# A transformer block on one core: two heads of shifted scores and one exponential per step

## The chip, the cores and the metric

One core of one Trainium2 chip runs the whole program. The metric is device time in microseconds (us), median over several runs. PE is TensorE (PEld its weight loads), DVE VectorE, ACT ScalarE, POOL GpSimd, SP SyncE, which here only issues DMAs.

## The reference

For 16 batches of 256 positions and 128 features: an adaptive layer norm, attention with 16 heads of 8 features (rotary positions, softmax), a gated residual; then a second adaptive layer norm, a three-layer network with weights of plus or minus one, and another gated residual.

```
h = _layernorm(x) * (1 + ca) + sa
q, k, v = h @ w_q.T, h @ w_k.T, h @ w_v.T          # 16 heads of 8
q, k = rope(q), rope(k)
att = softmax(einsum('bqhd,bkhd->bhqk', q, k) / sqrt(8))
x = x + ga * (einsum('bhqk,bkhd->bqhd', att, v).reshape(b, s, 128) @ w_o.T)
h = _layernorm(x) * (1 + cb) + sb
x = x + gb * (s2 * (relu2(s1 * (relu2(s0 * ([h, -h] @ k0)) @ k1)) @ k2))
```

The gates ga and gb are kept at least 0.25 away from zero; relu2 is 2 * relu.

## The kernel before, in words

Each head's q and k are split into three bf16 parts and stacked so that one matmul of 64 rows gives the exact product. Two heads (one step) use the two halves of the 128 rows: head 2s has rows 0 to 63, head 2s+1 rows 64 to 127. ST holds these stacks for four batches in a ring. A batch has STEPS = 8 steps.

Scores are computed twice. The first pass (`scores_for_max`, L1164) writes both heads of a step to two PSUM banks of S1, and DVE takes the maximum of every row (`maxima`, L898). The negated maxima are split by POOL (`split_max`, L490 to L496), turned by PE (`turn_max`, L1192), copied by ACT (L713, MROW) and written by a DMA as an extra row of the stack (L322). The second pass (`shifted_scores`, L1176) then gives scores less the maximum, transposed; ACT takes the exponential (`exps`, L691) into PT, and PE weighs the values with it (`weigh_values`, L1210), four heads (a quad) at a time.

PSUM has eight banks: S1 takes four (two steps of two heads), S2 two (one bank of [128, 2 tiles, 256] for each of two heads), OT one, P one. In the second pass head h writes bank h % 2 of S2, and waits until the exponential of head h-2 has been read:

```
wait(pe, exp_ready, b.count(HEADS, h - 1))
...
act.activation(PT[:, h % (2 * QUAD), :, :], S2[h % 2][:, :, :], ACT.Exp)
```

Every engine runs its own program, written by hand and held together by semaphores; the order on each engine is fixed. `iteration(b)` exists for every engine. On PE, step s of batch b issues `shifted_scores(b, 2s)`, the four first-pass matmuls of the step four further on (rows 64 to 127 first, then 0 to 63; LEAD = 4, so steps 0 to 3 work for the later half of batch b+1 and steps 4 to 7 for the first half of batch b+2), and `shifted_scores(b, 2s+1)`. These eight matmuls are called a burst below. Then follow, by step: 0 the q and k projection of batch b+3 (L1138); 1 the last quad of batch b-1; 2 `turn_y` (L1227); 3 quad 0 and `turn_y_back` (L1233); 4 the v projection (L1151); 5 quad 1 and `turn_max`; 6 the output projection (L1243); 7 quad 2. On ACT, step s issues two exponentials and then one copy: step 1 OT (L696), 3 YT (L701), 4 V (L683), 5 MROW (L713), 6 ATT (L706), 7 `modulate` (L664). DVE has a maximum in every step, and the rotary multiplication (L890) in step 0.

Batches 0 and 9 to 15 are written out, batches 1 to 8 are a loop of two turns over four. In the last two batches the layers of the network begin on PE, and after batch 15 PE, ACT and DVE run the rest of the network for eight groups.

POOL's iteration b: `gate_weights(b-1)` (L503, WO times the gate row GA), the layer norm of batches ahead (L436 to L447), `split_max(b+1)`, in batch 9 `signs()` (nine small instructions, L575 to L588), `rotate_and_split(b+3)` (L453 to L469) which makes the parts that SP's DMAs stack (L317), and `add_attention` (L508). SP's iteration b: clear the max rows (L327), swap (L333), rows of the norm (L343, L338, L348), `max_rows(b+1)` (L322), a piece of the gates in batches 0 and 1 (`load_gates`, L360), `whole_stack(b+3)` (L317, six DMAs). GATE_PIECES = [0, 4, 16] cuts the gate rows, 64 KB of GA for each batch, into two loads.

## Time and profile before

| | us |
|---|---|
| median of 3 runs | 352.35 |
| the runs | 350.65, 352.35, 355.91 |
| the profiled execution | 351.31 |
| its span | 349.4 |
| PE busy | 316.3 (91%) |
| DVE busy | 267.6 (77%) |
| ACT busy | 225.7 (65%) |
| POOL busy | 200.1 (57%) |
| DVE maxima, L898, 128 | 153.1 |
| ACT exponentials, L691, 256 | 139.5 |

The profiled execution took 1.9 us more than its span, and lies 1.0 us under the median. Up to about 38 us the first batches are prepared; batches 0 to 15 run from there to 251 us; the rest is the network. Matmuls of different row halves overlap, so the lengths of single matmuls do not add up; the starts tell more.

### The profile page before, as it was taken

The numbers are of one execution on the slowest core, as the hardware profiler recorded it, in microseconds if no ns is written. First come the engines' busy times: TensorE is split into PE (matmuls) and PEld (weight loads), VectorE is DVE, ScalarE is ACT, GpSimd is POOL, SyncE is SP. The second block draws the span as 40 slices with busy tenths as digits, with TensorE's granted clock in tenths as the row PEclk, the third lists the DMA queues.
The fourth block names the chain that finished last, engine by engine and source line by source line (L and its number), as shares of the span: only waits on it lengthen the run. The fifth ranks groups of instructions, "written<-read, shape, count | busy, mean of one in ns | idle before, by whom it ended". The sixth has DMA issues, their size and how long they took to land.

```text
span 349.4 us, 8615 instructions
## 1 busy us (share of the span) xinstructions
PE 316.3 (91%) x2849; PEld 196.7 (56%) x2849; DVE 267.6 (77%) x448; ACT 225.7 (65%) x450; POOL 200.1 (57%) x318
## 2 busy tenths in 40 slices
PE   2854799899999999999979999999989999999994
PEld 2731345455555555555545554445567888888882
DVE  3879879899999999999968998865356677667442
ACT  3260477788888888887967888877535555464531
POOL 4577784967977977977976859961122033113100
PEclk9985579999999999999999999999999999999999
DMA  6974236755545545545345323000000000000000
GB/s 181 297 143 118 59 85 160 203 125 130 134 114 134 132 108 130 136 104 135 92 122 129 86 61 93 9 8 3 2 0 32 30 0 30 30 7 23 30 32 31
DMA packets 44862, 30.37 MB, mean 87 GB/s; under 512 B 6032, under 2 KB 42784, under 8 KB 44832
## 3 DMA queue, kind: packets, MB, share of 16 engines
q1 hardware_dynamic: 44384, 29.71, 33.5%
q10 hardware_dynamic: 448, 0.27, 0.4%
q8 instruction: 17, 0.28, 0.3%
q14 instruction: 13, 0.11, 0.1%
HBM read 9.84 MB, written 2.30 MB: 35 GB/s over the span
## 4 chain that ended last, share of the span: by engine, by line
PE 67%; DMA 7%; POOL 7%; DVE 6%; issue 6%; ACT 4%; SPq 2%; ACTq 0%; DVEq 0%; POOLq 0%
PE OT L1210 14%; PE S L1176 10%; PE S L1330 8%; PE S L1329 8%; PE S L1164 5%; DVE NMAX L898 4%; PE P L1138 3%; DMA ST<-QKP 3%; DMA ST<-MROW 2%; PE P L1227 2%; PE P L1151 2%; PE P L1339 2%; PE P L1243 2%; ACT OTS L696 2%; PE P L1340 2%
## 5 line engine op out<-in xcount | busy, mean ns | idle before, releaser
L898 DVE TENSOR_REDUCE NMAX<-S 128x4 f32<-128x1024 f32 x128 | 153.1, 1217 | 20.1 <-PE S L1164 18.7
L691 ACT ACTIVATE PT<-S 128x512 f32<-128x512 f32 x256 | 139.5, 600 | 26.4 <-PE S L1176 24.1
L1176 PE MATMUL S<-ST 64*128 64x256 bf16 x512 | 85.6, 278 | 4.7 <-DMA ST<-MROW 2.7
L1164 PE MATMUL S<-ST 64*128 64x256 bf16 x512 | 77.5, 287 | 9.6 <-DVE NMAX L898 6.1
L1210 PE MATMUL OT<-PT,VS 128*32 128x256 f32 x1024 | 69.4, 389 | 0.2 <-ACT PT L691 0.2
L989 DVE SCALAR_TENSOR_TENSOR LO<-S,HI 128x512 fp32r<-128x512 f32 x64 | 41.9, 687 | 31.3 <-ACT HI L754 30.4
L1176 PEld LDWEIGHTS S<-ST 64*128 64x128 bf16 x512 | 33.4, 95 | 41.0 <-ACT PT L691 21.3
L754 ACT ACTIVATE HI<-S 128x512 fp32r<-128x512 f32 x56 | 30.8, 605 | 33.0 <-PE S L1330 31.0
L1329 PE MATMUL S<-HI,W 128*128 128x512 f32 x128 | 51.6, 403 | 0.4 <-DVE LO L989 0.4
L1330 PE MATMUL S<-LO,W 128*128 128x512 f32 x128 | 50.7, 396 | 0.0
L1164 PEld LDWEIGHTS S<-ST 64*128 64x128 bf16 x512 | 36.1, 96 | 17.1 <-DVE NMAX L898 9.0
L1210 PEld LDWEIGHTS OT<-PT,VS 128*32 128x32 f32 x1024 | 26.9, 110 | 25.2 <-issue 13.5
L557 POOL TENSOR_TENSOR FHLO<-FH,FHHI 128x512 fp32r<-128x512 f32 x8 | 10.3, 1288 | 53.2 <-DVE FHHI L976 53.2
L1329 PEld LDWEIGHTS S<-HI,W 128*128 128x128 f32 x128 | 24.1, 188 | 6.3 <-DVE LO L989 0.6
L1330 PEld LDWEIGHTS S<-LO,W 128*128 128x128 f32 x128 | 24.1, 188 | 5.4
L508 POOL TENSOR_TENSOR X<-ATT,X 128x256 f32 (+1 forms) x16 | 11.7, 731 | 17.2 <-ACT ATT L706 17.2
L480 POOL TENSOR_TENSOR QKP<-QK,QKP 128x512 bf16<-128x512 f32 x16 | 18.6, 1160 | 2.3
L490 POOL TENSOR_TENSOR NPART<-NMAX,NZERO 128x32 bf16<-128x32 f32 x16 | 4.0, 251 | 27.4 <-DVE NMAX L898 27.4
L469 POOL TENSOR_TENSOR QKP<-REST,QKP 128x512 bf16<-128x512 f32 x15 | 17.3, 1156 | 1.2
L453 POOL TENSOR_TENSOR QK<-TURNED,SWAPPED 128x512 f32<-128x512 f32 x13 | 16.6, 1277 | 1.7 <-DMA SWAPPED<-TURNED 1.7
L466 POOL TENSOR_TENSOR REST<-QK,QKP 128x512 f32<-128x512 f32 x15 | 17.4, 1157 | 0.0
L713 ACT ACTIVATE MROW<-P 128x256 bf16<-128x256 bf16 x16 | 6.1, 384 | 16.2 <-PE P L1192 16.2
(131 smaller groups left out, 471.1 us busy)
## 6 DMA issues: line engine op xcount, KB each, us to landing
ST<-QKP SPq DMA_DIRECT2D x94, 128.0 KB, 2.6
SWAPPED<-TURNED SPq DMA_DIRECT2D x52, 64.0 KB, 2.0
LNB<-ln_rows SPq DMA_DIRECT2D x12, 256.0 KB, 3.1
out<-OUT SPq DMA_DIRECT2D x8, 256.0 KB, 2.1
XT<-in_x_t SPq DMA_DIRECT2D x12, 128.0 KB, 2.2
X<-in_x SPq DMA_DIRECT2D x1, 1024.0 KB, 8.7
ST<-MROW SPq DMA_DIRECT2D x16, 64.0 KB, 2.0
ST<-NOROW SPq DMA_DIRECT2D x12, 64.0 KB, 2.5
```

The lines of the kernel that those rows point to most:

```text
L466: pool.tensor_tensor(REST[:, :, :], QK[:, :, :], QKP[b.pair][:, :, 0, :], ALU.subtract).then_inc(rest_ready, 1)
L469: pool.tensor_tensor(QKP[b.pair][:, :, 2, :], REST[:, :, :], QKP[b.pair][:, :, 1, :], ALU.subtract).then_inc(part3, 1)
L480: pool.tensor_tensor(QKP[b.pair][:, :, 1, :], QK[:, :, :], QKP[b.pair][:, :, 0, :], ALU.subtract).then_inc(part2, 1)
L691: act.activation(PT[:, h % (2 * QUAD), :, :], S2[h % 2][:, :, :], ACT.Exp).then_inc(exp_ready, 1)
L754: act.activation(HI[layer][:, kb, :], layer_bank(g, layer, kb), ACT.Relu).then_inc(hi_ready, 1)
L898: dve.tensor_reduce(NMAX[:, b.pair, :, :, j].rearrange("p t a -> p a t"), S1[j % 2][:, :, :, :], AX.X, ALU.max, negate=True).then_inc(max_ ...
L989: dve.scalar_tensor_tensor(LO[layer][:, kb, :], layer_bank(g, layer, kb), 0.0, HI[layer][:, kb, :].bitcast(f32), ALU.max, ALU.subtract).th ...
L1164: ins = pe.matmul(S1[j % 2][:, a, t, :], rows[:, 0, t * LANES:(t + 1) * LANES], rows[:, 1, :], start=True, stop=True)
L1176: ins = pe.matmul(S2[h % 2][:, t, :], rows[:, 1, t * LANES:(t + 1) * LANES], rows[:, 0, :], start=True, stop=True)
L1210: ins = pe.matmul(OT[BLOCK * c:BLOCK * c + BLOCK, 0 if packed else 1, :], value_block(b.slot, quad, t, c), PT[:, h % (2 * QUAD), t, :], st ...
L1329: pe.matmul(layer_bank(g, 1, f), w, HI[0][:, kb, :], start=(kb == 0), stop=False)
L1330: ins = pe.matmul(layer_bank(g, 1, f), w, LO[0][:, kb, :], start=False, stop=(kb == BLOCKS - 1))
```

## The change

S2 becomes one tensor over the same two banks. `shifted_scores(b, s)` writes both heads of a step, after one wait for the exponential of the step before, and ACT reads both banks with one exponential of 1024 columns. All counts of `s2_ready` and `exp_ready` go by steps. In a burst the four shifted matmuls now stand together ahead of the four of the first pass, in which rows 0 to 63 come first. `signs()` moves on POOL from behind `split_max` to behind `normalise_turned`, and `gate_weights` behind both. The gate rows come in three pieces, of 2, 6 and 8 batches; the second and third are issued in batches 1 and 2, behind the stack's DMAs.

```diff
-GATE_PIECES = [0, 4, BATCHES]
+GATE_PIECES = [0, 2, 8, BATCHES]
...
-        S2 = [ps(f"S2{n}", [LANES, TILES, SEQ]) for n in range(2)]
+        S2 = ps("S2", [LANES, 2, TILES, SEQ])
...
-                if b.known < 2:
-                    load_gates(b.known)
+                if b.known == 0:
+                    load_gates(0)
                 if prep.exists():
                     whole_stack(prep)
+                if b.known in (1, 2):
+                    load_gates(b.known)
...
-                if tail.exists():
-                    gate_weights(tail)
                 if later.exists():
                     normalising_rows(later)
                 if ahead.exists():
                     normalise_turned(ahead)
+                if b.known == SIGNS:
+                    signs()
+                if tail.exists():
+                    gate_weights(tail)
...
                 if following.exists():
                     split_max(following)
-                if b.known == SIGNS:
-                    signs()
...
-            def exps(b, h):
-                wait(act, s2_ready, b.count(HEADS, h + 1))
-                if h % QUAD == 0:
-                    wait(act, pv_ready, b.count(4, h // QUAD - 1))
-                act.activation(PT[:, h % (2 * QUAD), :, :], S2[h % 2][:, :, :], ACT.Exp).then_inc(exp_ready, 1)
+            def exps(b, s):
+                wait(act, s2_ready, b.count(STEPS, s + 1))
+                if s % (QUAD // 2) == 0:
+                    wait(act, pv_ready, b.count(QUADS, 2 * s // QUAD - 1))
+                at = 2 * s % (2 * QUAD)
+                act.activation(PT[:, at:at + 2, :, :].rearrange("p h t q -> p (h t q)"),
+                               S2[:, :, :, :].rearrange("p h t q -> p (h t q)"), ACT.Exp).then_inc(exp_ready, 1)
...
-            def shifted_scores(b, h):
-
-                base, n = HALF * (h % 2), h // 2
-                if h == 0:
+            def shifted_scores(b, s):
+
+                if s == 0:
                     wait(pe, mrows_ready[b.slot], b.in_slot(16))
-                wait(pe, exp_ready, b.count(HEADS, h - 1))
-                rows = ST[b.slot][base:base + HALF, n, :, :]
-                for t in range(TILES):
-                    ins = pe.matmul(S2[h % 2][:, t, :], rows[:, 1, t * LANES:(t + 1) * LANES], rows[:, 0, :],
-                                    start=True, stop=True)
+                wait(pe, exp_ready, b.count(STEPS, s))
+                for half in range(2):
+                    rows = ST[b.slot][HALF * half:HALF * half + HALF, s, :, :]
+                    for t in range(TILES):
+                        ins = pe.matmul(S2[:, half, t, :], rows[:, 1, t * LANES:(t + 1) * LANES], rows[:, 0, :],
+                                        start=True, stop=True)
                 ins.then_inc(s2_ready, 1)
```

On PE, step 0 of an iteration of the kernel before (L1176 the shifted scores, L1164 the first pass, L1138 the projections, L90 register work for waits):

```order
L1176 MATMUL S<-ST 128x256 x2
L90 REGISTER_ALU
L1164 MATMUL S<-ST 128x256 x4
L90 REGISTER_ALU
L1176 MATMUL S<-ST 128x256 x2
L90 REGISTER_ALU
L1138 MATMUL P<-HT,WQ 128x256
L1138 MATMUL P<-HT,WK 128x256
```

and of the changed kernel, where the shifted scores are L1180, the first pass L1168 and the projections L1142:

```order
L1180 MATMUL S<-ST 128x256 x4
L90 REGISTER_ALU
L1168 MATMUL S<-ST 128x256 x4
L90 ISA
L1142 MATMUL P<-HT,WQ 128x256
L1142 MATMUL P<-HT,WK 128x256
```

The second pair of shifted matmuls has moved from the end of the burst to its head.

On POOL, the iteration of batch 9 before (NPART is the split of the maxima, MOD the first row of `signs`):

```order
L503 TENSOR_TENSOR WOG<-WO,GA 128x128
L436 TENSOR_TENSOR VAR<-MEANVAR,CONST 128x2
L438 TENSOR_TENSOR MEANVAR<-VAR,CONST 128x2
L444 TENSOR_TENSOR CENT<-XT,LNB 128x256
L447 TENSOR_TENSOR XN<-CENT,LNB 128x256
L490 TENSOR_TENSOR NPART<-NMAX,NZERO 128x4x8
L492 TENSOR_TENSOR NREST<-NMAX,NPART 128x32
L494 TENSOR_TENSOR NPART<-NREST,NZERO 128x4x8
L496 TENSOR_TENSOR NPART<-NREST,NPART 128x4x8
L575 TENSOR_SCALAR MOD<-MOD 128x16
L576 TENSOR_SCALAR SIGN<-SCALE 128x2
```

and from the last instruction of `signs` on in the changed kernel:

```order
L590 TENSOR_SCALAR MOD<-MOD,SIZE 128x16
L505 TENSOR_TENSOR WOG<-WO,GA 128x128
L492 TENSOR_TENSOR NPART<-NMAX,NZERO 128x4x8
L494 TENSOR_TENSOR NREST<-NMAX,NPART 128x32
L496 TENSOR_TENSOR NPART<-NREST,NZERO 128x4x8
L498 TENSOR_TENSOR NPART<-NREST,NPART 128x4x8
L455 TENSOR_TENSOR QK<-TURNED,SWAPPED 128x512
```

The signs now stand ahead of the wait for the maxima, and the rotation (QK) follows the split directly.

On SP, the issues of batch 1 before, from the max rows on:

```order
L322 DMA ST<-MROW 16x8x256
L360 DMA GA<-gate_rows 128x1536
L317 DMA ST<-QKP 16x16x256 x5
L317 DMA ST<-QKP 16x8x512
L327 DMA ST<-NOROW 16x8x256
L333 DMA SWAPPED<-TURNED 32x2x256 x4
```

and now:

```order
L322 DMA ST<-MROW 16x8x256
L317 DMA ST<-QKP 16x16x256 x5
L317 DMA ST<-QKP 16x8x512
L360 DMA GA<-gate_rows 128x768
L327 DMA ST<-NOROW 16x8x256
L333 DMA SWAPPED<-TURNED 32x2x256 x4
```

The piece of the gates has half the size and stands behind the stack, ahead of the clearing and the swap; one of 128x1024 stands at the same place in batch 2.

## Rows read from the trace of the kernel before

**Rows 1.** The page's granted clock of PE, in 40 slices of the span, tenths of full
```profile
PEclk9985579999999999999999999999999999999999
```

**Rows 2.** Busy time of one loop iteration: us, busy us (x instructions) by engine, PEclk, DMA, GB/s
```profile
130.62:143.38 12.76, 12.57 (x153) 6.97 (x150) 11.82 (x17) 10.76 (x23) 10.28 (x16) 1.00 0.51 125
```

**Rows 3.** Timeline of PE, iteration of batch 7: start us, us, engine line op
```profile
130.62 0.28 PE L1176 MATMUL S<-ST 64*128 64x256 bf16 x1
...
130.85 0.27 PE L1176 MATMUL S<-ST 64*128 64x256 bf16 x1
...
131.16 0.70 PE L1138 MATMUL P<-HT,WQ 128*128 128x256 f32 x2
...
132.22 0.28 PE L1176 MATMUL S<-ST 64*128 64x256 bf16 x1
...
133.77 0.28 PE L1176 MATMUL S<-ST 64*128 64x256 bf16 x1
...
135.14 0.28 PE L1176 MATMUL S<-ST 64*128 64x256 bf16 x1
...
137.23 0.28 PE L1176 MATMUL S<-ST 64*128 64x256 bf16 x1
...
138.41 0.28 PE L1176 MATMUL S<-ST 64*128 64x256 bf16 x1
...
138.87 0.39 PE L1176 MATMUL S<-ST 64*128 64x256 bf16 x2
...
140.41 0.28 PE L1176 MATMUL S<-ST 64*128 64x256 bf16 x1
...
141.66 0.28 PE L1176 MATMUL S<-ST 64*128 64x256 bf16 x1
```

**Rows 4.** Timeline of ACT, same iteration; in brackets idle before, and its releaser
```profile
132.65 1.09 ACT L691 ACTIVATE PT<-S 128x512 f32<-128x512 f32 x2 [0.44 <-PE S L1176]
133.90 0.60 ACT L696 ACTIVATE OTS<-OT 128x512 f32<-128x512 f32 x1 [0.17 <-PE OT L1210]
134.40 2.26 ACT L691 ACTIVATE PT<-S 128x512 f32<-128x512 f32 x4
...
137.73 1.08 ACT L691 ACTIVATE PT<-S 128x512 f32<-128x512 f32 x2
```

**Rows 5.** Groups of ACT by shape: line, op, tiles, shapes, count, busy us, mean ns
```profile
L691 ACT ACTIVATE PT<-S 128x512 f32<-128x512 f32 x256 | 139.5, 600 | 26.4 <-PE S L1176 24.1
...
L785 ACT ACTIVATE ST<-ONE 128x1024 f32<-128x1024 f32 x6 | 6.0, 1044 | 0.0
```

**Rows 6.** Waits of PE between 60 and 235 us: us in total, times, longest
```profile
PE S L1164 <- DMA ST<-QKP: 2.2, 1, 2.2
PE S L1176 <- DMA ST<-MROW: 1.4, 2, 0.9
```

**Rows 7.** Chain of waits in time order: start us, us, what
```profile
44.74 1.87 PE OT L1210 x16
...
63.28 3.23 DMA ST<-MROW
...
135.92 1.00 PE OT L1210 x16
```

**Rows 8.** Timeline of POOL, iteration of batch 9
```profile
163.43 0.25 POOL L490 TENSOR_TENSOR NPART<-NMAX,NZERO 128x32 bf16<-128x32 f32 x1 [1.87 <-DVE NMAX L898]
...
164.62 0.27 POOL L575 TENSOR_SCALAR MOD<-MOD 128x16 f32<-128x16 f32 x1
...
166.80 0.34 POOL L588 TENSOR_SCALAR MOD<-MOD,SIZE 128x16 f32<-128x16 f32 x1
```

**Rows 9.** Timeline of PE, steps 1 to 3 of batch 0
```profile
42.05 0.39 PE L1176 MATMUL S<-ST 64*128 64x256 bf16 x1 [0.26 <-ACT PT L691]
...
43.34 0.39 PE L1176 MATMUL S<-ST 64*128 64x256 bf16 x1 [0.20 <-ACT PT L691]
```

**Rows 10.** Timeline of ACT, the same steps
```profile
43.98 1.08 ACT L691 ACTIVATE PT<-S 128x512 f32<-128x512 f32 x2 [0.21 <-PE S L1176]
```

More of the change, by code:

```diff
@@ L190, in adaln_block @@
         S1_BANKS = [S1[n][:, a, :, :].rearrange("p t k -> p (t k)") for n in range(2) for a in range(2)]
-        S2_BANKS = [S2[n][:, :, :].rearrange("p t k -> p (t k)") for n in range(2)]
+        S2_BANKS = [S2[:, n, :, :].rearrange("p t k -> p (t k)") for n in range(2)]
         MOD_PSUM = S1_BANKS[3]
@@ L228, in adaln_block @@
         gates_turned, grows_copied, wog_ready = sem("gates_turned"), sem("grows_copied"), sem("wog_ready")
-        grows_stored, ga_loaded = sem("grows_stored"), [sem(f"ga_loaded{n}") for n in range(2)]
+        grows_stored, ga_loaded = sem("grows_stored"), [sem(f"ga_loaded{n}") for n in range(3)]
         fw_ready = sem("fw_ready")
@@ L324, in clear_max_rows @@
             def clear_max_rows(b):
-                wait(sp, s2_ready, b.count(HEADS, -(RING - 1) * HEADS))
+                wait(sp, s2_ready, b.count(STEPS, -(RING - 1) * STEPS))
                 sp.dma_start(slot_rows(b, MAX_SLOT)[:, :, 0, :], NOROW[:, :]).then_inc(stack_ready[b.slot], 16)
@@ L475, in first_part @@
                     wait(pool, stack_ready[before.slot], stacked(before))
-                wait(pool, s2_ready, b.count(HEADS, -(RING - 1) * HEADS))
+                wait(pool, s2_ready, b.count(STEPS, -(RING - 1) * STEPS))
                 rotated(b, QKP[b.pair][:, :, 0, :]).then_inc(part1, 1)
@@ L631, in _ @@
                 for j in range(RING):
-                    if j == RING - 1:
+                    if j == GATE_PIECES[1]:
                         pool.wait_ge(ga_loaded[1], 16)
                     iteration(Batch(turn, 1 + j))
+            pool.wait_ge(ga_loaded[2], 16)
             for b in range(9, BATCHES):
@@ L717, in iteration @@
                 for s in range(STEPS):
-                    exps(b, 2 * s)
-                    exps(b, 2 * s + 1)
+                    exps(b, s)
                     if tail.exists():
@@ L1157, in scores_for_max @@
                 base = HALF * a
-                if j == 0 and a == 1:
+                if j == 0 and a == 0:
                     wait(pe, stack_ready[b.slot], stacked(b))
-                if a == 1:
+                if a == 0:
                     wait(pe, max_ready, b.count(STEPS, j - 1))
@@ L1196, in weigh_values @@
             def weigh_values(b, quad):
-                wait(pe, exp_ready, b.count(HEADS, QUAD * quad + QUAD))
+                wait(pe, exp_ready, b.count(STEPS, (QUAD * quad + QUAD) // 2))
                 if b.early():
@@ L1256, in iteration @@
                     m, j = b.plus(1 + (s + LEAD) // STEPS), (s + LEAD) % STEPS
-                    shifted_scores(b, 2 * s)
+                    shifted_scores(b, s)
                     if m.exists():
-                        scores_for_max(m, j, 1)
-                        scores_for_max(m, j, 0)
-                    shifted_scores(b, 2 * s + 1)
+                        for a in range(2):
+                            scores_for_max(m, j, a)
                     if prep.exists() and s == PE_AT["qk"]:
@@ L1383, in first_pass @@
                 for j in pairs:
-                    for a in (1, 0):
+                    for a in range(2):
                         scores_for_max(Batch(0, n), j, a)
@@ L1407, in _ @@
             f_layer1(0, 3)
-            pe.wait_ge(exp_ready, HEADS * BATCHES)
+            pe.wait_ge(exp_ready, STEPS * BATCHES)
             f_layer0(1, (0,))
```

## The prediction

> **What bounds the kernel now.** I read the page first, then the busy time of single loop iterations, then the timelines of PE and ACT over the eight steps of one iteration, and last the waits and the chain.
>
> The table of one iteration (batch 7, from the start of one batch's shifted scores to the next) is 12.76 us long, with PE busy for 12.57, DVE 11.82, ACT 10.76 and POOL 10.28 [rows 2]. PE sets the pace, DVE is close behind, ACT has two microseconds to spare. So whatever shortens ACT alone buys nothing, and whatever makes PE wait costs directly. That is the main thing to see, since this change is a trade of ACT's time against PE's freedom.
>
> The timeline of PE gives the start of each burst [rows 3]: 130.62, 132.22, 133.77, 135.14, 137.23, 138.41, 140.41, 141.66, and 143.38 for the next batch [rows 2]. The eight steps are 1.60, 1.55, 1.37, 2.09, 1.18, 2.00, 1.25 and 1.72 us long. A clean burst takes 0.54: its pairs of matmuls start at 0, 0.12, 0.23 and 0.34, and the next work starts at 131.16. In step 5 the second head's pair starts at 138.87, 0.46 behind the start of the burst, where 130.85 - 130.62 = 0.23 is clean: it waits 0.23 for the exponential of two heads before. The same wait is 0.16 in steps 3 and 7.
>
> The step of ACT: the exponentials of a burst start 0.43 after it (132.65 against 132.22), two of them take 1.09, and the first reads only the first pair [rows 3, 4]. One exponential of 512 columns takes 0.60 [rows 5]. In batch 0, at a lower clock, the exponentials start 0.64 after the burst (43.98 against 43.34) [rows 9, 10].
>
> One more number is needed, the time from the end of an exponential to the matmul that waits for it. In step 5 the pair at 138.87 waits for the second exponential of step 4, which began at 137.73 as one of two that take 1.08 together, so ended at 138.81 [rows 3, 4]. The release takes 0.06.
>
> **Part 1: one pair of banks.** Before, the burst of step s+1 could begin once the first exponential of step s was done, and its last pair once the second was. Now nothing of the burst can begin until the one wide exponential is over, and everything on PE behind it waits too, the first-pass matmuls that feed DVE included. So a step can't be shorter than
>
> (burst to exponential) + (wide exponential) + (release).
>
> The first is 0.43 as before: now all four shifted matmuls come in the first two pairs, which start at 0 and 0.12, just as the first head's two did. In the loop it is 0.50 where the step is even, behind a copy (137.73 against 137.23), and 0.63 in step 2, where the OT copy, released by PE's last quad, stands ahead (134.40 against 133.77) [rows 3, 4]. The release is 0.06.
>
> The wide exponential isn't in this trace. Its nearest row is the only ACT instruction of 1024 columns, 1.044 us; the bounds are 0.60, the one-bank exponential, and 1.20, two of them end to end [rows 5]. I take 1.04, which is 0.05 less than the present pair.
>
> That makes 1.53 in general, 1.60 in steps 0, 4 and 6, and 1.73 in step 2. Against this stands PE's own work in the step, which I take from the present length less the wait inside the burst, for those waits go: a single wait is left, at its head. Step by step, the larger one:
>
> - 0: PE 1.60, ACT 1.60: 1.60, no change
> - 1: PE 1.55: no change
> - 2: 1.37 becomes 1.73, +0.36
> - 3: PE 2.09 - 0.16 = 1.93, -0.16
> - 4: 1.18 becomes 1.60, +0.42
> - 5: PE 2.00 - 0.23 = 1.77, -0.23
> - 6: 1.25 becomes 1.60, +0.35
> - 7: PE 1.72 - 0.16 = 1.56, -0.16
>
> The sum is +0.58 an iteration. For batches 1 to 12, twelve iterations, +7.0. Queued behind the new wait on PE are the first-pass matmuls and then the step's projection or quad: in steps 2, 4 and 6 of the old order they start up to 0.4 later, and DVE, which waits for the first pass, gets its scores as much later. DVE has 12.76 - 11.82 = 0.94 of idle and the iteration grows to 13.34, so DVE doesn't become the bound.
>
> Batch 0 runs partly at a lower granted clock, slices of 5 in tenths [rows 1]. Its steps 1 and 2 are 1.29 long (42.05 to 43.34) and become 0.64 + 1.04 + 0.06 = 1.74 [rows 9, 10]: +0.9 for both. Its other steps I set at +0.1 together. The last three batches have no q and k projection in step 0 and network layers in others; I have no clean row for each and estimate +0.3 a batch, half of 0.58, bounds 0 and 0.6: +0.9.
>
> **Part 2: the signs.** In batch 9 they take 164.62 to 167.09 or so, about 2.5 us, between the split and the rotation of batch 12, while just ahead POOL was idle for 1.87, waiting for the maxima [rows 8]. This delay comes out as PE's one wait for a stack DMA, 2.2 us, in the next iteration [rows 6]. Now the signs fill that idle time; 2.5 - 1.9 = 0.6 of delay remains, which the 0.58 of growth of the iteration and the present margin of the stack cover. Gain 2.2. What is late next: the row of maxima, which is behind the same split and has that 0.6 too; its copy on ACT stands in step 5, over 3 us behind the maxima, so nothing.
>
> **Part 3: the gates.** The row of maxima of batch 2 took 3.23 to land [rows 7], while the load of 768 KB of gates was issued right behind it. PE waited 0.9 for it, and 0.5 more in the iteration behind the signs: 1.4 together [rows 6]. Now this row is issued with no gates near. Gain 1.4. The pieces of 384 and 512 KB now stand ahead of the swap; the issue delays SP's next ones, and the swapped rows may land a microsecond late, an estimate from the 3.23 above, of which about a third is delay. POOL then waits up to 1 us twice; the stack's margin hides it. I take 0, bounds 0 and 1.5.
>
> **The sum.** 7.0 + 1.0 + 0.9 - 2.2 - 1.4 = +5.3. Execution 351.3 becomes 356.6; the median lies 1.0 above the profiled execution, so 352.35 + 5.3 = 357.6. About 2% (345.3 and 359.4) is what a measurement of this kernel can tell from no change.
>
> **A rule against the change.** A lower clock is seen here early, when PE has been waiting for the preparation, and not later, through waits of up to 2.2 us [rows 1, 6]. The Trainium skill, "TensorE: Matmul & The Clock Gate", section "A second HAM failure mode: psum-queue depth-cycling", says that a kernel which cycles through PSUM banks can leave PE idle briefly but so often that its clock falls again and again. By that page the new short waits, three an iteration, could do harm beyond their length; the trace so far doesn't show it. It is rival C.
>
> The same page, section "HAM oscillation — how this bites in real kernels", tells of a kernel where double-buffered PSUM gave no further gain. By that rule losing it would cost nothing, which is rival E.
>
> **Rivals.**
>
> A, the forecast: 357.6. Chance 0.60, own range 354 to 360.5.
>
> B, the stalls stay. The single-buffer cost is as forecast, but the gates ahead of the swap, or the signs ahead of the split, bring the same DMA waits elsewhere: 357.6 + 3.6 = 361.2. For it: POOL has only 12.76 - 10.28 = 2.5 us an iteration. Against: the iteration grows. Chance 0.13.
>
> C, the clock falls in one or more iterations. A quad takes 1.87 at the low level against 1.00 at the high one [rows 7], +0.9 for each of four, and eight bursts +0.4 each by the ratio of 0.64 to 0.43: some 7 us for one iteration, 365. Chance 0.05.
>
> D, the wide exponential takes 1.20: 0.16 more in steps 0, 2, 4 and 6 and about 0.13 in 1 and 7, +0.9 for twelve iterations and the rest in proportion: 357.6 + 12 = 370. Against: the fixed part of an instruction is paid once. Chance 0.04.
>
> E, the single buffer costs nothing. If PE waits elsewhere for as long already, only the gains of parts 2 and 3 remain: 352.35 - 3.6 = 348.8. Against: steps 4 and 6 are 0.3 us shorter than ACT's loop. Chance 0.11.
>
> F, faster: the wide exponential is so short that the loop is never the limit. It decides below 1.18 - 0.50 - 0.06 = 0.62 us. Then the waits inside the bursts vanish, 0.16 + 0.23 + 0.16 = 0.55 an iteration, twelve times 6.6: 352.35 - 6.6 - 3.6 = 342.2. For it: the bound of 0.60 alone. Against: the row of 1.044. Chance 0.07.
>
> **How the numbers follow.** Faster is F, 0.07. Slower is B, C and D, 0.22, and the upper part of A, 0.09: 0.31. The rest, 0.62, is within 2%. The range 348 to 362.5 takes in A, B and most of E and leaves out F, C and D, 0.16, and the lower part of E.
>
> **What would show it.** Right: iterations of 13.2 to 13.4 us; bursts of steps 4 and 6 that start 1.60 after the one before, released by ACT; ACT rows of 1024 columns near 1.04; steps 3 and 5 shorter than now; no wait of PE for the stack's DMA in batch 10 and none of 0.9 for the row of maxima in batch 2. Wrong: iterations still of 12.8 (E or F), a granted clock below 1.00 past batch 0 (C), or new waits for SWAPPED on POOL that reach PE (B).

## The result and the profile after

The changed kernel takes 357.19 us in the median of four runs (355.75 to 359.07), the kernel before 351.5 beside it. The ratio is 1.0188, with a 95% interval of 1.0146 to 1.0229. The forecast was 357.6 in a range of 348 to 362.5. The likeliest case came, but not through every term of its sum: one gain of the sum didn't come at all, another was for the most part already contained in the cost beside it, and the clock in batch 0 adds a cost that the sum hadn't. That the two absolute times lie within 0.4 is in part luck, since the forecast started from a median of 352.35 where 351.5 was measured: by the ratio the change costs 6.6 us, not 5.3.

The profiled execution took 359.07, its span 357.3 against 349.4. This is one of the longer runs, so the 7.9 us between the two spans are more than the 5.7 between the medians.

First the iterations. Each number is the time from the first shifted matmul of one batch to that of the next, in us; the first is the start of batch 0, the last what follows the start of batch 15. This table is worked out from the timelines of PE.

```
               start   b0    b1    b2    b3    b4    b5    b6    b7    b8    b9   b10   b11   b12   b13   b14   rest
before         37.78 15.03 13.82 12.86 12.76 12.76 12.84 12.76 12.76 12.76 12.60 15.57 12.60 12.61 12.73 13.53 113.60
after          38.24 16.65 14.64 13.35 13.35 13.29 13.37 13.35 13.35 13.35 14.06 13.19 13.19 13.19 13.16 13.78 113.75
```

A loop iteration is 13.35 instead of 12.76, one of the written-out batches 13.19 instead of 12.60: +0.59, where the forecast was +0.58. Before, batches 1, 2, 5 and 10 stand above this clean length, by 4.2 in all; after, batches 1 and 9 do, by 2.1. The difference between the spans is then 12 x 0.59 = 7.1, less 4.2, plus 2.1, plus 1.6 in batch 0, 0.8 in batches 13, 14 and the rest, and 0.5 ahead of batch 0: 7.9.

The table of stretches shows batch 7 and batch 10 of the kernel after (busy time and instructions of each engine, then the granted clock).

```profile
core 0: us, PE busy (x) PEld busy (x) DVE busy (x) ACT busy (x) POOL busy (x), PEclk, DMA share, GB/s
136.23:149.58 13.35, 12.27 (x149) 6.69 (x149) 11.98 (x17) 10.50 (x15) 10.28 (x16) 1.00 0.49 119
176.99:190.18 13.19, 12.27 (x148) 6.70 (x149) 11.13 (x12) 10.06 (x14) 9.47 (x15) 1.00 0.45 116
```

Beside [rows 2], ACT has 0.26 less work in an iteration and PE 0.30 less counted, and yet the iteration is longer: PE is now busy for 12.27 of 13.35, so it stands idle for 1.08. DVE with 11.98 isn't the bound either. No engine is full. What sets the pace is a loop through two engines. It is seen in the timelines of PE and of ACT over batch 7, which answer to [rows 3, 4].

```profile
start us, us, engine line op out<-in xcount [idle before <-releaser]
136.23 0.40 PE L1180 MATMUL S<-ST 64*128 64x256 bf16 x4
...
139.39 0.40 PE L1180 MATMUL S<-ST 64*128 64x256 bf16 x4
...
141.09 0.40 PE L1180 MATMUL S<-ST 64*128 64x256 bf16 x4 [0.26 <-ACT PT L695]
...
143.01 0.40 PE L1180 MATMUL S<-ST 64*128 64x256 bf16 x4
...
144.61 0.40 PE L1180 MATMUL S<-ST 64*128 64x256 bf16 x4 [0.34 <-ACT PT L695]
...
146.37 0.40 PE L1180 MATMUL S<-ST 64*128 64x256 bf16 x4
...
147.97 0.40 PE L1180 MATMUL S<-ST 64*128 64x256 bf16 x4 [0.28 <-ACT PT L695]
```

```profile
start us, us, engine line op out<-in xcount [idle before <-releaser]
138.28 1.02 ACT L695 ACTIVATE PT<-S 128x1024 f32<-128x1024 f32 x1 [0.52 <-PE S L1180]
...
140.01 1.02 ACT L695 ACTIVATE PT<-S 128x1024 f32<-128x1024 f32 x1
...
143.53 1.02 ACT L695 ACTIVATE PT<-S 128x1024 f32<-128x1024 f32 x1
```

Take step 4. Its burst starts at 143.01, its exponential at 143.53 (behind a copy, 0.52), takes 1.02 and ends at 144.55, and step 5's burst starts at 144.61, 0.06 later. That is the loop: 0.52 + 1.02 + 0.06 = 1.60. PE had finished its work of the step and stood for 0.34. Step 2 goes 139.39, 140.01, 141.03, 141.09: 0.62 + 1.02 + 0.06 = 1.70. The eight steps are 1.61, 1.55, 1.70, 1.92, 1.60, 1.76, 1.60 and 1.61.

The page has the wide exponential as one group, and the waits of PE between 60 and 240 us show what it costs and what else PE waited for (in total, times, longest).

```profile
L695 ACT ACTIVATE PT<-S 128x1024 f32<-128x1024 f32 x128 | 131.0, 1023 | 40.2 <-PE S L1180 39.1
```

```profile
engine line waited for: us in total, times, longest us
PE S L1180 <- ACT PT L695: 13.1, 43, 0.9
PE P L1231 <- ACT OTS L701: 2.3, 13, 0.3
PE S L1180 <- DMA ST<-MROW: 2.1, 2, 1.2
```

Beside [rows 6]: the wait of 2.2 for the stack's parts, behind the signs, is gone. The waits for the row of maxima are not, they have grown from 1.4 to 2.1. The first of them is in the chain of waits, at the same place as in [rows 7]:

```profile
65.31 0.39 ACT MROW L718
65.70 0.02 issue
65.72 3.70 DMA ST<-MROW
69.41 0.12 issue
69.53 0.40 PE S L1180 x4
```

This row took 3.23 to land before, with a load of 768 KB of gates behind it. Now no gates are near, and it takes 3.70.

The clock, last. From batch 1 on it is never below full while PE works, as before. But batch 0 itself runs longer at the lower of the two levels, a granted clock of 0.50 (1.2 GHz). The windows of before and of after from the first shifted matmul on to the rise of the clock:

```profile
37.80:47.50 9.70, 9.24 (x61) 4.14 (x61) 7.04 (x12) 4.80 (x10) 6.67 (x21) 0.50 0.30 83
```

```profile
38.20:50.20 12.00, 10.56 (x69) 5.19 (x71) 8.50 (x13) 5.40 (x7) 8.04 (x22) 0.50 0.30 88
```

In both of these executions the low stretch is one of the longest seen. The other traces show something else. In e3_wide, e10_wide_signs, e11_all_again and e7_two_exps below, all with the single pair of banks, the clock rises early in batch 0 and then falls a second time, for 3.4 us. None of the six traces with two single banks has this. Here are, for e3_wide, the stretch from the rise to the fall and the low stretch that follows, and for e8_signs_again, with two single banks, the time behind its rise, where the clock stays up:

```profile
41.94:45.35 3.41, 1.72 (x25) 0.86 (x25) 3.23 (x5) 2.42 (x3) 1.71 (x3) 1.00 0.41 116
45.35:48.76 3.41, 3.41 (x27) 1.69 (x24) 1.67 (x2) 1.75 (x3) 2.22 (x6) 0.50 0.42 105
```

```profile
43.08:46.50 3.42, 3.11 (x39) 1.54 (x36) 2.99 (x5) 2.63 (x6) 1.94 (x4) 1.00 0.43 95
```

Between the rise and the fall PE was busy for 1.72 us in e3_wide: it waited twice, 1.7 in all, for the wide exponential. In e8_signs_again it was busy for 3.11 in the same time. The waits go with the fall but don't settle it alone: e5_code_shift, also with the wide exponential, has PE busy for 1.88 there, and its clock stayed up. Batch 0 took 14.51 in it, against 15.42 to 15.79 with the second fall.

### The profile page after: what moved, and what is told of

Read it like the earlier page. It is cut to its first block, busy times and chain, and to the rows that moved or that the text cites. A ratio compares the mean times of both kernels' runs of the same rounds, so it can differ in the third digit from the quotient of the medians.

```text
span 357.3 us, 8319 instructions
## 1 busy us (share of the span) xinstructions
PE 312.3 (87%) x2849; PEld 193.3 (54%) x2849; DVE 270.0 (76%) x448; ACT 220.6 (62%) x322; POOL 199.8 (56%) x318
## 4 chain that ended last, share of the span: by engine, by line
PE 66%; ACT 14%; issue 7%; DVE 5%; DMA 4%; SPq 1%; POOL 1%; ACTq 1%; DVEq 0%; POOLq 0%
PE OT L1214 17%; ACT PT L695 13%; PE S L1180 12%; PE S L1332 8%; PE S L1333 8%; PE S L1168 5%; PE P L1142 4%; DMA ST<-MROW 3%; DVE NMAX L902 2%; PE P L1342 2%; PE P L1343 2%; PE S L1319 2%; PE S L1320 2%; DMA X<-in_x 2%; PE P L1237 2%
## 5 line engine op out<-in xcount | busy, mean ns | idle before, releaser
L695 ACT ACTIVATE PT<-S 128x1024 f32<-128x1024 f32 x128 | 131.0, 1023 | 40.2 <-PE S L1180 39.1
L1180 PE MATMUL S<-ST 64*128 64x256 bf16 x512 | 51.8, 280 | 19.1 <-ACT PT L695 15.4
L1168 PE MATMUL S<-ST 64*128 64x256 bf16 x512 | 52.6, 285 | 6.7 <-DVE NMAX L902 6.6
L1180 PEld LDWEIGHTS S<-ST 64*128 64x128 bf16 x512 | 15.3, 94 | 55.3 <-ACT PT L695 38.8
L1214 PEld LDWEIGHTS OT<-PT,VS 128*32 128x32 f32 x1024 | 26.9, 110 | 25.2 <-issue 13.8
L1168 PEld LDWEIGHTS S<-ST 64*128 64x128 bf16 x512 | 25.8, 97 | 13.3 <-DVE NMAX L902 9.3
L455 POOL TENSOR_TENSOR QKP<-TURNED,SWAPPED 128x512 bf16<-128x512 f32 x13 | 16.5, 1269 | 0.0
```

What stands on the lines that cost most here:

```text
L455: return pool.tensor_tensor(dst, TURNED[:, :, 0:SEQ], SWAPPED[:, :, :], ALU.subtract)
L695: act.activation(PT[:, at:at + 2, :, :].rearrange("p h t q -> p (h t q)"), S2[:, :, :, :].rearrange("p h t q -> p (h t q)"), ACT.Exp).then ...
L1168: ins = pe.matmul(S1[j % 2][:, a, t, :], rows[:, 0, t * LANES:(t + 1) * LANES], rows[:, 1, :], start=True, stop=True)
L1180: ins = pe.matmul(S2[:, half, t, :], rows[:, 1, t * LANES:(t + 1) * LANES], rows[:, 0, :], start=True, stop=True)
L1214: ins = pe.matmul(OT[BLOCK * c:BLOCK * c + BLOCK, 0 if packed else 1, :], value_block(b.slot, quad, t, c), PT[:, h % (2 * QUAD), t, :], st ...
```

## The experiments

Ratios are against the kernel before on the same chip. "Wide" is a kernel with the single pair of banks and the exponential of 1024 columns.

### One part at a time

e1_signs moves the signs and the gate weights in the kernel before, on POOL, and nothing else:

```diff
 def iteration(b):                      # POOL
-    if tail.exists():
-        gate_weights(tail)
     ...
         normalise_turned(ahead)
+    if b.known == SIGNS:
+        signs()
+    if tail.exists():
+        gate_weights(tail)
     ...
         split_max(following)
-    if b.known == SIGNS:
-        signs()
```

> The kernel before with the signs and the gate weights moved on POOL, nothing else. Theory: the 3.0 us by which the iteration of batch 10 was longer than its neighbours (15.57 against 12.60) go, so 348.5 against 351.5, ratio 0.991; one wait for a row of maxima may stay. Rival (the stall only moves into the next wait, for the row of maxima): ratio 0.998 to 1.002.

Measured: 349.18 us (348.34 to 352.51), 0.9948 [0.9908, 0.9987]. Batch 10 fell from 15.57 to 12.99, 2.6 of it. So the wait behind the signs was real, and the move takes it away. The ratio fell little more than half as far as expected (0.991). A possible reason: the profiled execution had another stall, in batch 2, which took 17.53. One trace can't tell how many runs had it. The chain of waits through it:

```profile
66.89 7.59 DMA ST<-QKP
...
74.61 0.40 PE S L1164 x4
...
76.83 1.86 PE OT L1210 x16
```

```profile
76.50:80.00 3.50, 3.50 (x33) 1.50 (x30) 1.93 (x4) 1.85 (x4) 3.36 (x4) 0.62 0.00 0
```

A stack's DMA took 7.59 while the 768 KB of gates, issued 4.5 ahead of it, landed after 9.05. PE stood for 3.0, and then the granted clock fell to 0.5 for 3.4 us: the quad took 1.86 against 1.00. Nothing of this was in the trace of before, nor in that of e8_signs_again, the same kernel. A smaller case is in e10_wide_signs below: there a stack's DMA, issued 4.7 behind the same 768 KB, took 5.54, and PE stood for 1.1.

e2_gates cuts and places the gates alone:

```diff
-GATE_PIECES = [0, 4, BATCHES]
+GATE_PIECES = [0, 2, 8, BATCHES]
...
-    if b.known < 2:
-        load_gates(b.known)
+    if b.known == 0:
+        load_gates(0)
     if prep.exists():
         whole_stack(prep)
+    if b.known in (1, 2):
+        load_gates(b.known)
```

> The kernel before with the three gate pieces in their new places, nothing else. Theory: the slow row of maxima at the end of batch 1 (3.2 us before, 3.7 us in the changed kernel, where no gates were in flight) lies on a load of PE's instructions that falls just behind it, and not on the gates: the row still takes 3 us or more, batch 1 stays at 13.8 us and the ratio is 1.000 within 0.002. Rival, the prediction's (the gates slow it): the row takes 2.05 us, batch 1 is 12.9 us, ratio 0.997.

Measured: 352.19 (350.45 to 354.97), 1.0016 [0.997, 1.0061]. The row of maxima of batch 2 did land in 2.10 instead of 3.23, and batch 1 fell to 12.85. But those of the three batches behind it took 2.92 to 2.93 instead of 2.05 to 2.12, and batches 2 to 4 grew to 13.36, 13.45 and 13.53. The expectation had the row at 3 us or more and batch 1 at 13.8, so on both it missed, and the trace gave the rival's numbers; only the ratio near 1.000 was right. This alone can't tell whether the gates' absence made the row fast: no packet of code began behind it in this trace either (the section on the row of maxima explains these packets). The gain of 1.0 in batch 1 was more than given back by batch 4.

e3_wide is the changed kernel with the signs and the gates as before.

```diff
 (against the changed kernel)
-GATE_PIECES = [0, 2, 8, BATCHES]
+GATE_PIECES = [0, 4, BATCHES]
...
-    if b.known == 0:
-        load_gates(0)
+    if b.known < 2:
+        load_gates(b.known)
...
+    if tail.exists():
+        gate_weights(tail)
     if later.exists():
...
-    if b.known == SIGNS:
-        signs()
-    if tail.exists():
-        gate_weights(tail)
...
         split_max(following)
+    if b.known == SIGNS:
+        signs()
```

> The kernel before with the shared pair of banks, the wide exponential and the new order of the burst, nothing else. Theory: an iteration of the loop is 13.35 us instead of 12.76, batches 1 to 12 lose 0.59 each, batch 0 some 1.5, the last three 0.8 together: 9 to 10 us, 361, ratio 1.027, less what the slower iteration takes off the stack's wait in batch 10 (0.5 to 1). Rival (part of the loss comes from the moved signs and gates): iteration 13.35 too, but ratio below 1.019, that of the changed kernel.

Measured: 358.64 (358.44 to 359.58), 1.0203 [1.0138, 1.0269], less than the 1.027 expected. The iterations are 13.35 and 13.19, as after. The one that tells something is batch 10, where the signs are in the way: 14.14. That is 0.95 over its neighbours, not 2.97 as in the kernel before. The signs delay POOL as much as ever: the rotation begins 10.96 behind the start of batch 9 in the kernel before and 11.00 behind it here. But PE, where it doesn't wait, asks for the stack 19.2 us behind that start in the narrow kernels (e8) and 20.2 in the wide ones (e5). The stack's last DMA also took 2.53 here and 3.99 before, in the execution that was profiled. Together the two take away the wait of 2.2 for the stack. In e2_gates, narrow and with that DMA at 2.53, PE waited 0.7 for the stack and then 2.3 for the row of maxima, so in the narrow kernel about 3 us are lost either way. The 0.95 that remain here are a wait for the row of maxima. SP's delayed queue issues it right behind the norm's rows:

```profile
184.97 0.32 SPq L348
185.28 0.04 issue
185.33 3.22 DMA ST<-MROW
```

### The two others of each pair

e10_wide_signs is the changed kernel with the gates as before, e11_all_again the changed kernel itself, in the same call.

```diff
 (e10, against the changed kernel)
-GATE_PIECES = [0, 2, 8, BATCHES]
+GATE_PIECES = [0, 4, BATCHES]
...
-    if b.known == 0:
-        load_gates(0)
+    if b.known < 2:
+        load_gates(b.known)
     if prep.exists():
         whole_stack(prep)
-    if b.known in (1, 2):
-        load_gates(b.known)
```

> The changed kernel with the gates in their old two pieces and old place; wide exponential and moved signs stay. Theory (the gates' place neither helps nor hurts where an iteration takes 13.35 us): within 0.003 of the full change measured beside it, batch 10 at 13.2 us, batch 4 at 13.3. Rival (the gates' move is a gain, as the prediction had it): 0.003 or more slower than the full change.

> The full change once more, beside the version without the moved gates. Theory: ratio to the kernel before 1.017 to 1.021, iteration 13.35. Rival (part of the first result was that chip's): outside of this.

Measured: 357.49 (356.43 to 358.27), 1.0189 [1.0162, 1.0216], and 358.19 (356.35 to 359.74), 1.0204 [1.0158, 1.0249]. Both expectations held, for the ratios and for the clean iterations. The gates' place makes no difference beside the wide exponential that can be told. Nor do the signs: with them moved or not (e10, e3) the ratio is 1.0189 or 1.0203, some 0.5 us, where e3's batch 10 allows 0.95. The stalls behind DMAs change place rather than go. e11 is the changed kernel unaltered, and its batches 1 and 9 are clean (13.48 and 13.19), but batches 3 and 10 are not (13.97 and 14.22); e10 stands in batches 2, 9 and 13. Between 52 and 240 us PE's waits for DMAs are 2.1 in after, 1.9 in e11, 2.7 in e10 and 2.6 in e3.

e6_moves joins the edits of e1 and e2, with the banks as before; e9_moves_again is the same kernel in five rounds, and e8_signs_again is e1 again, beside it.

```diff
 (e6 and e9: e1's edit on POOL and this; e8: e1's edit alone)
-GATE_PIECES = [0, 4, BATCHES]
+GATE_PIECES = [0, 2, 8, BATCHES]
...
+    if b.known in (1, 2):
+        load_gates(b.known)
```

> The kernel before with both moves, signs and gates, but two single banks and two exponentials as before. Theory: the iteration stays at 12.76, the stall of batch 10 goes (2.6 us as with the signs alone), and the 768 KB of gates can't delay the stack as it did in the profile with the signs alone (iteration of batch 2 17.5 us): 347.5 to 348.5, ratio 0.990 to 0.993, the fastest of all that compute everything. Rival (the gates' new place costs what the signs' gains): ratio 0.997 to 1.000.

> The kernel before with the signs moved, once more and next to the version with both moves. Theory: 2.6 us of stall in batch 10 are gone in every run, ratio 0.992 to 0.995, a gain clear of 1.0. Rival (the first measurement was luck): an interval that holds 1.0.

> The kernel before with both moves, on the same chip as the version with the signs alone. Theory (the slow rows of maxima come from code loads and from the norm's rows close ahead, not from the gates, so the gates' place gains nothing, and shifts the swap by an issue): within 0.003 of the version with the signs alone, on the slower side. Rival (the gates' load of 768 KB costs in some runs): faster than the signs alone by 0.003 or more.

Measured: e6 350.33 (348.86 to 352.49), 0.9994 [0.9958, 1.003]; e8 347.97 (346.01 to 353.8), 0.9896 [0.9864, 0.9928]; e9 349.72 (347.62 to 352.45), 0.9947 [0.9914, 0.998]. e6 was expected at 0.990 to 0.993 and e9 within 0.003 of e8; both missed, on the slower side. So the best kernel here is e8: the banks as before and only the signs moved. It is faster than the kernel before by 1%, and by the two ratios about 3% faster than the changed one. The new gates take something back from it. Measured beside each other, the medians lie 1.75 us apart; from the single runs that the ratios use I work out a difference of 1.7, with an interval of 0.7 to 2.7. The traces suggest where: a stall in batch 4 in both e6 and e9 (14.36 and 13.83), which e8 hasn't (12.76). SP's queue in e9 shows what goes with it:

```profile
101.04 0.33 SPq L348 DMA_DIRECT2D LNB<-ln_rows  x1
101.41 0.58 SPq L322 DMA_DIRECT2D ST<-MROW  x1
```

Here the rows of the norm (256 KB) are issued 0.37 ahead of the row of maxima, which then took 3.26. In e8 they are issued 1.27 ahead (100.62 and 101.89), and it took 2.19. The forecast's side effect of the gates, a POOL that waits for the swapped rows, is there too, in the waits of POOL from 50 to 120, of e9 and then of e8:

```profile
POOL QK L455 <- DMA SWAPPED<-TURNED: 2.0, 2, 1.0
```

```profile
POOL QK L453 <- DMA SWAPPED<-TURNED: 0.4, 1, 0.4
```

### What the wide exponential costs, and why

e4_half_exp shortens the loop by its exponential. It leaves out half of the exponentials, so its result is not that of the block; PE's work stays the same:

```diff
-act.activation(PT[:, at:at + 2, :, :]..., S2[:, :, :, :]..., ACT.Exp)
+act.activation(PT[:, at:at + 2, 0, :], S2[:, :, 0, :], ACT.Exp)
```

> The changed kernel with the exponential taken over only one tile of each head (512 columns out of the same two banks); the other half of PT is set to zero once at the start and stays so. Theory (the loop burst, exponential, release is what lengthens steps 2, 4 and 6): the loop falls to 0.44 + 0.60 + 0.06 = 1.10, no step is bound by it, an iteration is PE's own work: 1.61 + 1.55 + 1.37 + 1.92 + 1.19 + 1.76 + 1.25 + 1.55 = 12.2 us, and the time 357 - 12 x 1.15 = 343 or so, ratio to the kernel before 0.975. Rival (the new order of the burst, or the single wait at its head, costs by itself): iterations stay above 12.8 us, ratio above 1.0.

Measured: 344.46 (344.05 to 345.83), 0.9804 [0.974, 0.9869], where 343 and 0.975 were expected. The exponential takes 0.60, the step is no longer bound by it, and batches 7 and 8 fall from 13.35 to 12.30 and 12.32. In the waits of PE over the same batches as above, ACT's part shrinks from 13.1 to 1.0, and DMAs come up in its place:

```profile
PE S L1180 <- DMA ST<-MROW: 4.3, 7, 1.1
PE P L1231 <- ACT OTS L701: 2.7, 14, 0.4
PE S L1168 <- DMA ST<-QKP: 1.4, 2, 0.8
PE S L1180 <- ACT PT L696: 1.0, 2, 0.5
```

So one pair of banks costs nothing by itself. It costs because the loop through it is longer than PE's work in three of the eight steps (2, 4 and 6). With the loop cut short, even the 12.76 of the kernel before is beaten, since the waits inside its bursts (0.55 an iteration) are gone. This is the mechanism of rival F: it is right, and its condition, an exponential of 0.6 for two heads, is not met by the real kernel.

e7_two_exps lengthens the loop, by doing the same 1024 columns in two instructions:

```diff
-act.activation(PT[:, at:at + 2, :, :]..., S2[:, :, :, :]..., ACT.Exp).then_inc(exp_ready, 1)
+act.activation(PT[:, at, :, :], S2[:, 0, :, :], ACT.Exp)
+act.activation(PT[:, at + 1, :, :], S2[:, 1, :, :], ACT.Exp).then_inc(exp_ready, 1)
```

> The changed kernel, but ACT takes the shared pair of banks with two exponentials of 512 and tells PE after the second. Theory: the loop grows by what one wide instruction saves, 1.09 - 1.02 = 0.07, in steps 2, 4 and 6, and by about 0.05 in steps 0, 1 and 7, where the loop passes PE's own work (1.59 against 1.55, 1.67 against 1.61): iteration 13.7 us, 12 times 0.33 = 4 us more than the changed kernel, ratio to the kernel before 1.030. Rival (the width of the instruction does not matter, since PE hides it): iteration 13.35 and ratio 1.019.

Measured: 360.33 (358.52 to 361.04), 1.0262 [1.0186, 1.0339], iterations of 13.64, and PE's waits for ACT in the same stretch grow from 13.1 to 15.2:

```profile
PE S L1180 <- ACT PT L696: 15.2, 42, 1.0
```

ACT's timeline has the pair of step 4 in batch 7, whose burst starts at 142.60:

```profile
143.12 0.60 ACT L695 ACTIVATE PT<-S 128x512 f32<-128x512 f32 x1
143.62 0.59 ACT L696 ACTIVATE PT<-S 128x512 f32<-128x512 f32 x1
```

It takes 1.09 from 143.12 to 144.21, and the next burst starts at 144.26. That step is 1.66 long and step 6 too, where the wide exponential has 1.60 in both; step 7 grew by 0.06 as well, step 0 by 0.05 and steps 1 and 2 by 0.03 each. Expected were 13.7 and 1.030. Longer and shorter loop, both move the iteration as the sum of burst, exponential and release says.

### The row of maxima

Where do the 3.70 us come from, if not from the gates? In the trace of the kernel after, the window of this DMA holds another packet, of the instruction queue:

```profile
q1 hardware_dynamic: 287, 0.18, 34.3%
q8 instruction: 1, 0.02, 4.7%
issues: line engine op xcount, KB each, median us to landing
ST<-QKP SPq DMA_DIRECT2D x2, 128.0 KB, 3.4
ST<-MROW SPq DMA_DIRECT2D x1, 64.0 KB, 3.7
```

This is the window from 66 to 68. Such a packet, 16 KB of PE's code, comes every 7 to 15 us while PE runs code that it hasn't run yet: in the first turn of the loop (batches 1 to 4) and from batch 9 on. While the loop takes its second turn, from 110 to 153 us, no trace has one. In this case it comes at 66.8, 1.1 behind the issue of the row. The next slow one, 3.44, in batch 9, has the same, at 174.6 against 173.50. In the kernel before there was one as well, at 64.3 against 63.28: the blame that the forecast laid on the gates may belong to it.

e5_code_shift puts 60 more instructions (waits that are fulfilled already) at the head of PE's program, so that its code is cut into packets at other places:

```diff
     pe.wait_ge(eye_loaded, 16)
+    for _ in range(120):               # 60 instructions in the program
+        pe.wait_ge(eye_loaded, 16)
```

> The changed kernel with 60 wait instructions more at the very start of PE's program, while PE is idle anyway; all they do is to push PE's code along by 60 instructions. Theory (the slow rows of maxima of batches 1 and 9, 3.70 and 3.44 us instead of 2.05, meet a 16 KB load of PE's instructions that starts about 1.2 us behind them): the loads come about 3 us earlier against the work, both rows land in 2.1 us, and batch 1 and batch 9 take 13.4 and 13.2 us instead of 14.64 and 14.06: 2 us, ratio 0.994 of the changed kernel's, 1.013 to the kernel before. Rival (other traffic of the same place slows them, such as the norm's rows or X): both rows stay above 3 us and nothing changes.

Measured: 360.74 (359.24 to 363.96), 1.0312 [1.0225, 1.0398]. The two rows of maxima landed after 2.02 and 2.02, batch 1 took 13.38 instead of 14.64 and batch 9 13.19 instead of 14.06. The packets moved by 4.2 us against the work: the one of batch 1 comes 7.65 and not 11.88 behind that batch's start, the one of batch 9 7.40 and not 11.62. In the window of the first row no instruction packet stands:

```profile
q1 hardware_dynamic: 1371, 0.84, 55.6%
issues: line engine op xcount, KB each, median us to landing
ST<-QKP SPq DMA_DIRECT2D x6, 128.0 KB, 2.5
ST<-MROW SPq DMA_DIRECT2D x1, 64.0 KB, 2.0
```

The total went the other way: I had taken the 60 waits to lie in idle time of PE, and they didn't. Its first matmul starts at 10.81 and not at 5.54, and batch 0 at 41.56 and not at 38.24. So the time of this kernel says nothing for or against the theory. Its rows of maxima speak for it, but not alone: in e11, the changed kernel unaltered, the packets of the same two batches came 0.6 earlier and 1.5 later than in after, and there too both rows were faster, 2.54 and 2.02. A third one, with a packet 1.05 behind it, took 3.60. In e5 itself one more row, of batch 4, took 3.02, with the norm's rows issued 0.4 ahead of it.

A count over the eleven traces of before, after and e1 to e9 (176 such DMAs) puts both causes side by side. 54 of them took over 2.2 us. 17 of these had a packet of PE's code begin 0.2 to 1.2 us behind their issue, 27 the norm's rows issued at most 1.45 ahead and landing 1.9 or more behind the row's issue, and 8 a smaller packet of code (8 KB) 0.8 to 1.6 behind. The two left had the norm's rows 1.5 and 1.8 ahead. Of the 122 that landed in time, one had a large packet at 1.6, one the norm's rows, and nine a smaller packet, four at 0.6 and five at 1.6. These limits were drawn after looking, so they fit by construction. But e10 and e11 came later and bear them out: of their 32 rows nine took over 2.2, five with the first, two with the second and two with the third, and of the 23 others none had any within these limits. And the later in the row's flight the large packet begins, the longer the row took: 2.27 to 2.44 at 0.2 to 0.4, 2.53 to 2.75 at 0.5 to 0.6, 2.98 to 3.70 at 0.85 to 1.2.

The gates can be judged from this. In batch 0 a load of 128 or 256 KB stood 0.6 behind the row with neither of the first two near, and the row took 2.05 to 2.06 in all twelve cases; those loads are small. The load of 768 KB behind the row of batch 2 was never without company. Where a packet of code was near too, the row took 3.23 at 0.98, 3.10 at 0.88 and 2.53 at 0.48 (before, e3, e10). Rows with no gates near and such a packet at 0.97 to 0.98, 0.85 and 0.51 took 3.14 to 3.51, 2.98 and 2.54. The gates add nothing that can be seen; no kernel has the 768 KB alone behind a row.

## Why the prediction was right, and where not

**Part 1, the loop: right.** The burst to the exponential was 0.43, 0.50 behind a copy and 0.63 in step 2; measured 0.44, 0.52 and 0.62. The wide exponential was taken at 1.04, from the only row of 1024 columns [rows 5]; measured 1.02. The release of 0.06 is 0.06. Seven of the eight steps came within 0.03, step 7 within 0.05, and the iteration at 13.35 against 13.34. That it is the loop, and that it can be moved either way, is shown by e4 and e7.

**Part 1, batch 0: the loop right, the clock missing.** The steps 1 and 2 were forecast at 1.74 and came at 1.73 and 1.74. The batch grew by 1.6, not by 1.0. The rest goes with the clock: after, 12.0 us of the batch run at the lower level, before 9.7. An estimate of the price: e1_signs, with the narrow loop and 3.9 us at that level, took 13.36 and before took 15.03, so 0.29 for each such microsecond, 0.67 for the 2.3. How long the first stretch lasts changes from execution to execution (it ends between 40.4 and 50.2 in these traces), in either kernel. With 3.6 to 5.1 us of it in the batch the narrow kernels took 13.36 to 13.58 (e1, e2, e6, e8, e9), and e5, the one wide kernel with 4.1 us and no second fall, 14.51: the 1.0 of the forecast is there. The second fall comes on top, about 1 us more, in e3, e10 and e11. I had no term for it.

**The last three batches: nearly.** Forecast +0.9; batches 13, 14 and what follows grew by 0.83 in all, 0.43 of it in batch 13.

**Part 2, the signs: the term that was mis-sized.** The gain of 2.2 is there in the kernel before (2.6 in e1's batch 10, 1% in e8). But I added it to a part 1 that had already taken most of it. With the wide loop alone, signs and gates as before, the excess of batch 10 fell from 2.97 to 0.95 (e3): the later request of PE covers 1.0 of it, and for the rest the runs show no single cause. What was left for the move is at most 0.95; e11, with the signs moved, lost 1.02 in batch 10 to a slow row of maxima all the same. In the wide kernel the move leaves no delay at all for the split: it begins 7.32 behind the start of batch 9 with and without it (after, e3). The 0.6 that the forecast kept is seen only in the narrow one (7.86 in e1, 7.29 before). The prediction did name this cover, "the 0.58 of growth of the iteration and the present margin of the stack", and used it only for the 0.6 of delay that would remain after the move, not for the 2.2 that it claimed as a gain.

**Part 3, the gates: the step that failed.** "Now this row is issued with no gates near. Gain 1.4." PE waited 2.1 for the rows of maxima after the change, in two places, and e10 and e11 tell no difference. The gates had been blamed because they stood right behind the row in SP's queue; rows with 768 KB of gates behind them took no longer than rows without, at the same distance of a packet of code. And 0.5 of the 1.4 was the wait behind the signs, where no gates were near even in the kernel before. What falls together with a slow row is a packet of code behind it, or the rows of the norm close ahead. For the first there is the count, with e10 and e11 as a test of it, and e5, which moved the packets and whose two rows became fast, as they did by chance in e11. For the second there is the count and the stalls of e6 and e9, and no kernel that moved the norm's rows alone. So both causes are likely, and neither is shown by an experiment that leaves no other. The old place of the gates has a price of another kind, the stack's DMAs behind 768 KB in e1 and e10, in two of its five traces.

**The sum.** +5.3 was 7.0 + 1.0 + 0.9 - 2.2 - 1.4. By the runs it is 7.1 + 1.1 + 0.8 = 9.0 for the wide loop without the clock, less 2.0 that the stall behind the signs shrinks by, which makes 7.0 (e3: 1.0203, 7.1 of 351, with an interval of 4.8 to 9.4); less up to 0.95 for the signs; nothing for the gates; about 6, and about 1 more where the clock falls a second time. The three measurements of this kernel and of e10 lie at 1.0188, 1.0204 and 1.0189, 6.6 to 7.2 by the ratio. The median of 357.19 hides a little of it. By the ratios the forecast of +5.3 is 1.3 to 1.9 short. Of the 3.6 of gains, at most 1 comes from the moves that were to bring them and 2.0 come with the wide loop, so 0.7 is missing there; the rest is about what the clock costs in batch 0. So the total is close partly because a gain put down to the wrong part came all the same.

**The rivals.** C falls for the iterations that it was priced for: the clock stays at full level from batch 1 on, with 43 waits of up to 0.9 for ACT. In batch 0 it came in small: behind two waits of up to 0.9 or 1.0 for the exponential the clock fell for 3.4 us in e3, e7, e10 and e11. I estimate the price at about 1 us, from the batch 0 of e3, e10 and e11 (15.42 to 15.58) against that of e5 (14.51). The Trainium skill, "TensorE: Matmul & The Clock Gate", section "A second HAM failure mode: psum-queue depth-cycling", tells of a kernel where brief idling between groups of matmuls made the clock go down and up. In batch 0 this case's traces agree, by these four falls. In the loop they don't: three waits of 0.26 to 0.34 in each 13.35 us left the clock at full, while one wait of 3.0 in e1 was followed by a fall. D falls with the 1.02. E falls with e3; steps 4 and 6 were shorter than ACT's loop by 0.42 and 0.35, a little more than the 0.3 that the forecast set against it. Its rule, from the same page of the Trainium skill, section "HAM oscillation — how this bites in real kernels", held for a kernel with other limits; here giving up the second buffer costs 0.59 in 12.76. B came in part: the rows of maxima still stall, in batches 1 and 9, by 1.3 and 0.9, but the gates' place isn't the cause, since e5 and e11 have the new place too and neither of these two stalls. F falls with the 1.02 as well, and e4 shows that only this stands in its way.

## What to carry to other kernels

A buffer that two engines pass to and fro costs the whole loop through both of them, burst to start, instruction, release; compare that sum with each step's own work, not with the mean of the iteration, and a fused instruction pays only if it brings the sum under it. The gain from a stall need not add to a change that lengthens the iteration, since the longer iteration may already hide it: size each one in the kernel as it will be. A wait that the steady loop bears can cost more near the start, where the clock is still coming up: look at the granted clock batch by batch, in more than one execution. And a slow DMA isn't explained by what its own queue issued behind it until the packets of every queue at that moment have been looked at, the instruction queues too.

## What the hardware showed that I had not expected

- A DMA of 64 KB that normally lands in 2.0 to 2.1 us took 2.3 to 3.7 where a 16 KB packet of code for PE began 0.2 to 1.2 us behind its issue (22 of 22 in the thirteen traces). In no trace did one come from 110 to 153 us, while the loop of batches 1 to 8 took its second turn. 60 more instructions moved them by 4.2 us against the work; between two executions of one and the same kernel they moved by 0.6 and 1.5, and stalls of a microsecond came and went with that as well.
- The same DMA took up to 3.3 when issued 0.4 us behind one of 256 KB; a load of 128 or 256 KB issued 0.6 behind it left it at 2.05 to 2.06 (twelve of twelve).
- The lower clock ahead of and in batch 0 lasted from 13.7 to 23.9 us at one stretch in otherwise like kernels, and its end lay anywhere from 40.4 to 50.2. This alone is worth over a microsecond between two executions.
- After that stretch the clock fell once more in batch 0, for 3.4 us, in four of the six traces with the whole exponential on one pair of banks, and in none of the six with two single banks.
- From batch 1 on the clock fell once in all traces while PE worked, for 3.4 us, behind a wait of 3.0. The wait of 2.2 in the kernel before [rows 6] left it at full.
